# Graph attention on one core: scores and contexts grouped for four graphs, every second slot

### What is the reference?

```python
h = relu(layernorm(x))
q, k, v = h @ Wq + bq, h @ Wk + bk, h @ Wv + bv          # split in 6 heads of 64
scores = q @ k.T / sqrt(64)                              # per graph and head, 128 x 128
probs = softmax(scores + where(adj, 0, -9e15))
out = x + (probs @ v, heads joined) @ Wf + bf
```

### Which lines change?

- In an even slot TensorE makes the scores of four graphs (duos t and t+1) in one row, and right behind them the contexts of four graphs (duos t-3 and t-2); in an odd slot it makes neither. Before, each slot had scores of two graphs and then contexts of two.
- The contexts go to the score banks `ps_s`, so each waits for the masked scores that lay there. The third graph's scores go to the query and key banks, the fourth's to `ps_m`, which waits for the second residual of the slot.
- The contexts of every second duo run one slot later; projections and the residual move from duo t-3 to t-4. Values are made in the duo's own slot.
- VectorE masks all four graphs' scores at the start of the odd slot and takes both low parts of the contexts there. ScalarE takes both high parts of the contexts at the start of the odd slot. The mask holds four graphs and is made every second slot. `pt` has three buffers instead of two.
- No product, split or softmax step is added or left out.

```diff
-LOAD, STATS, NORM, TURN, AHEAD, VALUES = 7, 6, 5, 4, 2, 1
-CONTEXT, LATE = 2, 3
+LOAD, STATS, NORM, TURN, AHEAD, LATE = 7, 6, 5, 4, 2, 4
...
-FIRST, LOOP_END = 4, 56
+FIRST, LOOP_END = 8, 56
# TensorE, in slot(t, k)
+                    if k % 2 == 1 and i == 0:          # qk_tile
+                        wait(pe, masked, 2 * t + 1)
...
+                    if k % 2 == 1:                     # values
+                        wait(pe, masked, 2 * t + 2)
...
+                def scores_of_group():
+                    wait(pe, qk_out, 3 * t + 6)
...
+                    wait(pe, ct_lo_ready, t - 3)
+                    for i in range(2):
+                        score_products(ps_s[:, i, :, :], k // 2, slice(i * NODES, (i + 1) * NODES))
+                    wait(pe, qk_out, 3 * t + 9)
+                    score_products(ps_qk, k // 2, slice(2 * NODES, 3 * NODES))
...
+                    wait(pe, y_ready, 2 * (t - LATE) + 2)
+                    score_products(ps_m, k // 2, slice(3 * NODES, 4 * NODES))
+
+                def contexts(d):
+                    u, ku = t - 3 + d, (k - 3 + d) % RING
+                    if not valid(u):
+                        return
+                    wait(pe, masked, 2 * t + 1 + d)
+                    wait(pe, v_ready, 2 * u + 2)
+                    for i in range(2):
+                        wait(pe, turned[ku % 2][i], 8 * (u - ku % 2) + 16)
+                        last = context_products(ps_s[:, d, i, :], i, ku)
+                    last.then_inc(ct_ps, 1)
...
-                qk_tile(0)
                 qk_tile(1)
-                projection(0)
-                values(0)
-                qk_tile(2)
-                values(1)
-                projection(1)
-                scores(0)
-                scores(1)
-                context(1, t - CONTEXT, (k - CONTEXT) % RING)
-                context(0, t - CONTEXT, (k - CONTEXT) % RING)
+                if k % 2 == 1:                         # behind qk_tile(0), values(0), values(1)
+                    projection(0)
+                    projection(1)
+                    qk_tile(2)
+                else:
+                    qk_tile(2)
+                    projection(0)
+                    projection(1)
+                    scores_of_group()
+                    contexts(0)
+                    contexts(1)
# ScalarE, in slot(t, k)
-                upper_context()
+                if k % 2 == 1:
+                    upper_context(0)
+                    upper_context(1)
                 exponentials(0, 0)
                 qk_upper(0)
                 exponentials(0, 1)
+                v_upper(0)
+                v_upper(1)
                 exponentials(1, 0)
                 qk_upper(1)
                 exponentials(1, 1)
-                v_upper(0)
                 upper_probs(0)
-                norm(0)
-                qk_upper(2)
+                if k % 2 == 1:
+                    norm(0)
+                    qk_upper(2)
+                else:
+                    qk_upper(2)
+                    norm(0)
                 upper_probs(1)
-                v_upper(1)
                 norm(1)
                 upper_h()
# VectorE, in slot(t, k); the order before is in the functions above
+                if k % 2 == 1:
+                    for i in range(2):
+                        masked_scores(i, t - 1, 0)
+                    for i in range(2):
+                        masked_scores(i, t, 1)
+                    maxima(0, t - 1, 0)
+                    lower_context(0)
+                    lower_context(1)
+                    maxima(1, t - 1, 0)
+                    qk_lower(0)
+                    reciprocals(0)
+                    lower_v(0)
                     lower_v(1)
+                    spread()
+                    spread_done()
+                    residual(0)
+                    mean_and_variance()
+                    qk_lower(1)
+                    residual(1)
+                    reciprocals(1)
+                    lower_probs(0)
+                    maxima(0, t, 1)
+                    qk_lower(2)
+                    lower_probs(1)
+                else:
+                    maxima(1, t - 1, 1)
+                    qk_lower(0)
+                    reciprocals(0)
+                    lower_v(0)
+                    lower_v(1)
+                    spread()
+                    spread_done()
+                    qk_lower(1)
+                    mean_and_variance()
+                    reciprocals(1)
+                    lower_probs(0)
+                    qk_lower(2)
+                    residual(0)
+                    lower_probs(1)
+                    residual(1)
```

More of the change, by code:

```diff
@@ L101, in graph_attention @@
         ps_s = ps("ps_s", [128, 2, 2, 512])
-        ps_qk = [ps(f"ps_qk{i}", [128, COLS]) for i in range(2)]
+        ps_qk = ps("ps_qk", [128, 2, COLS])
         ps_m = ps("ps_m", [128, 2, 512])
@@ L201, in load_x @@
                     u, r = t + LOAD, (k + LOAD) % RING
-                    if static and t < FIRST:
+                    if static and t < RING:
                         wait(sp, h_ready, u - RING + 1)
@@ L235, in turn_first @@
-                def turn_first():
-                    if valid(t - 1):
-                        if static:
[L239 to L257, removed]
+                def store(i):
+                    u = t - LATE
+                    if valid(u):
+                        if k % 2 == 1:
+                            wait(sp, parts_lo, 2 * (t - 1) + 1 + i)
+                        else:
+                            wait(sp, y_ready, 2 * u + 1 + i)
+                        sp.dma_start(out_rows[:, bass.ds(2 * u + i, 1), :].rearrange("n g f -> n (g f)"), y[:, i, :]
+                                     ).then_inc(stored[i], 16)
@@ new lines, in turn @@
+                def turn(i):
+                    u, b = t - 1, (k - 1) % 2
+                    if valid(u):
+                        if static:
+                            wait(sp, parts_lo, 2 * u + 1 + i)
+                        sp.dma_start_transpose(pt[:, turned_buffer((k - 1) % RING), i, :, :],
+                                               parts[:, b, i, :, :].rearrange("p a n -> p (a n)")).then_inc(turned[b][i], 16)
+                if not static or t != 1 - TURN:
+                    load_x()
@@ L258, in slot @@
+                load_residual()
                 turn_h()
[L259 to L262, removed]
+                for i in range(2):
+                    store(i)
+                    turn(i)
                 if static and t == 1 - TURN:
@@ L294, in store @@
                                  ).then_inc(stored[i], 16)
+                load_residual(61)
+                store(0, 58)
+                store(1, 58)
                 load_residual(62)
+                turn(0, 61)
                 store(0, 59)
-                turn(0, 61)
                 turn(1, 61)
@@ L302, in ending @@
                 turn(0, 62)
-                turn(1, 62)
                 store(0, 60)
                 store(1, 60)
+                turn(1, 62)
                 turn(0, 63)
+                store(0, 61)
                 turn(1, 63)
-                for u in range(61, DUOS):
+                store(1, 61)
+                for u in range(62, DUOS):
                     for i in range(2):
@@ L367, in score_products @@
                             rows = slice(odd * HEAD, (odd + 1) * HEAD)
-                            last = mm(ps_s[:, i, odd, pair * NODES:(pair + 1) * NODES], a[rows, group, pair, cols],
+                            last = mm(banks[:, odd, pair * NODES:(pair + 1) * NODES], a[rows, group, pair, cols],
                                       b[rows, group, pair, cols], start=n == 0, stop=n == 2)
@@ L379, in context_products @@
                             last = mm(to[rows, at], a[:, ku, i, f:f + HEAD],
-                                      pt[:, ku % 2, i, b + odd * PAIRS + pair, :], start=n == 0, stop=n == 2)
+                                      pt[:, turned_buffer(ku), i, b + odd * PAIRS + pair, :], start=n == 0, stop=n == 2)
                 return last
@@ L420, in projection @@
                         return
[L421 to L430, removed]
+                    wait(pe, ct_lo_ready, u + 1)
@@ L431, in scores @@
+                    wait(pe, v_ready, 2 * t + 1 + i)
+                    if static and u == 0:
+                        wait(pe, w_lo_ready, 4)
+                    projection_product(ps_m[:, i, 0:FEAT], i, k % 2, (proj_ps, 1))
+                def scores_of_group():
                     if not valid(t):
                         return
-                    at = (k % 2) * 2 + i
-                    cols = slice(at * NODES, (at + 1) * NODES)
-                    wait(pe, masked, 2 * (t - 1) + 1 + i)
@@ L477, in ending @@
-            def ending():
[L478 to L482, removed]
-                    score_products(i, u % RING // 2, slice(at * NODES, (at + 1) * NODES))
```

(132 more changed lines are left out.)

261 lines of the change are left out of this document (105 added, 156 removed).

### Where does the old version spend its time?

The page is one execution under the profiler, slowest core; times in us unless marked ns, Lnnn a source line. Parts: engine busy times, 40 slices in busy tenths (PEclk is TensorE's granted clock), DMA queues, the critical chain, the costliest instruction groups (busy, mean ns, idle before and its releaser), DMA issues.

```text
span 942.7 us, 25390 instructions
## 1 busy us (share of the span) xinstructions
PE 910.1 (97%) x8653; PEld 524.2 (56%) x8653; DVE 817.5 (87%) x1307; ACT 763.0 (81%) x2246; POOL 594.8 (63%) x590
## 2 busy tenths in 40 slices
PE   3989999999999999999999999999999999999977
PEld 1545555555555555555555555555555555555544
DVE  5788889988988988988988988998998998897785
ACT  4687888888888888888888888888888888887782
POOL 5466666666766666666666666666666676664462
PEclk9999999999999999999999999999999999999998
DMA  8558977767867867776776776776776786785576
GB/s 242 124 120 152 177 161 175 184 155 168 186 158 173 178 164 168 176 173 165 178 172 162 181 172 159 178 175 154 177 184 149 176 185 155 174 164 135 116 135 143
DMA packets 372992, 156.08 MB, mean 166 GB/s; under 512 B 322137, under 2 KB 372962, under 8 KB 372962
## 3 DMA queue, kind: packets, MB, share of 16 engines
q1 hardware_dynamic: 372944, 155.69, 71.6%
q10 hardware_dynamic: 18, 0.00, 0.0%
HBM read 54.99 MB, written 25.17 MB: 85 GB/s over the span
## 4 chain that ended last, share of the span: by engine, by line
PE 92%; DVE 4%; ACT 2%; DMA 1%; issue 1%; POOL 0%; SPq 0%; POOLq 0%
PE ps_qk L323 39%; PE ps_m L323 38%; PE ps_m L379 7%; PE ps_s L368 7%; ACT s L578 1%; DMA w_raw_k<-in_L_gnn_Wk 1%; DMA pt<-parts 1%; DVE largest L723 0%; DVE parts L870 0%; DVE s L935 0%; DVE s L823 0%; PE ps_s L323 0%; DVE ct_lo L951 0%; DVE q_lo L807 0%; DVE k_lo L807 0%
## 5 line engine op out<-in xcount | busy, mean ns | idle before, releaser
L1096 POOL TENSOR_TENSOR s<-s,inv_sums 128x768 f32<-128x768 f32 x122 | 179.2, 1469 | 172.5 <-DVE inv_sums L815 172.5
L578 ACT ACTIVATE s<-s,neg_max 128x128 f32<-128x128 f32 x732 | 282.7, 391 | 2.7 <-DVE neg_max L832 2.7
L323 PE MATMUL ps_m<-w_hi_v,ht 128*128 128x384 f16 x762 | 206.3, 326 | 0.0
L1087 POOL TENSOR_TENSOR x_res<-x_res,out_bias 128x768 f32<-128x768 f32 x61 | 110.8, 1817 | 111.8 <-DMA x_res<-in_x 111.8
L323 PE MATMUL ps_qk<-ht,w_hi_q 128*128 128x512 f16 x576 | 174.2, 384 | 3.7 <-DVE w_lo_q L716 3.4
L323 PE MATMUL ps_qk<-ht,w_hi_k 128*128 128x512 f16 x576 | 171.4, 379 | 1.6 <-DVE q_lo L807 1.6
L870 DVE TENSOR_TENSOR parts<-s,parts 128x768 f16<-128x768 f32 x122 | 136.3, 1118 | 10.6 <-ACT parts L600 10.6
L578 ACT ACTIVATION_READ_ACCUMULATOR s<-s,neg_max 128x1 f32 x732 | 139.8, 191 | 0.0
L590 ACT ACTIVATE ct_hi<-ps_m 128x768 f16<-128x768 f32 x59 | 47.8, 810 | 107.1 <-PE ps_m L379 107.1
L823 DVE SCALAR_TENSOR_TENSOR s<-ps_s,unscale,mask 128x768 f32<-128x768 f32 x123 | 124.6, 1013 | 4.3
L323 PE MATMUL ps_m<-w_lo_v,ht 128*128 128x384 f16 x381 | 124.2, 326 | 0.0
(11 more groups left out here) (126 smaller groups left out, 1828.2 us busy)
## 6 DMA issues: line engine op xcount, KB each, us to landing
x_in<-in_x SPq DMA_DIRECT2D x64, 384.0 KB, 3.1
x_res<-in_x SPq DMA_DIRECT2D x64, 384.0 KB, 3.4
out<-y SPq DMA_DIRECT2D x120, 192.0 KB, 2.3
adj_in<-in_adj SPq DMA_DIRECT2D x32, 64.0 KB, 2.7
pt<-parts SPq DMA_TRANSPOSE x128, 4.3
out<-x_res SPq DMA_DIRECT2D x8, 192.0 KB, 1.9
ht<-h_parts SPq DMA_TRANSPOSE x64, 3.7
w_raw_q<-in_L_gnn_Wq SPq DMA_DIRECT2D x1, 576.0 KB, 6.0
```

The lines of the kernel that those rows point to most:

```text
L323: last = mm(psum, parts_a[a](i), parts_b[b](i), start=n == 0, stop=n == len(todo) - 1)
L578: last = activation(s[:, b, i, hd, :], s[:, b, i, hd, :], ACT.Exp, bias=neg_max[:, b, i, hd:hd + 1], accum_out=sums[:, b, i, hd:hd + 1])
L1087: nc.gpsimd.tensor_tensor(x_res[:, r, :, :], x_res[:, r, :, :], out_bias[:, :].unsqueeze(1).to_broadcast([128, 2, FEAT]), ALU.add).then_in ...
L1096: nc.gpsimd.tensor_tensor(s[:, b, i, :, :], s[:, b, i, :, :], inv_sums[:, b, i, :].unsqueeze(2).to_broadcast([128, HEADS, NODES]), ALU.mul ...
```

### How fast was the old version?

| what | value |
|---|---|
| median of three runs | 945.0 us |
| the profiled execution | 944.66 us, span 942.7 us |
| granted TensorE clock, mean | 0.993 |
| TensorE busy (PE) | 910.1 us, 97% of the span |
| VectorE busy (DVE) | 817.5 us, 87% |
| ScalarE busy (ACT) | 763.0 us, 81% |
| GpSimd busy (POOL) | 594.8 us, 63% |
| 470 to 528 us: PE, DVE, ACT busy | 58.00, 51.88, 49.27 us of 58.00 |
| 0 to 60 us and 900 to 942.7 us: PE busy | 44.07 us and 30.83 us |
| chain that ended last | PE 92%, DVE 4%, ACT 2%, DMA 1% |
| ScalarE, one each, 508.6 to 522.8 us | high part of probabilities 0.83 us, of values 0.49 us, of h 0.84 us, norm of one graph 0.70 us |
| VectorE, one each, same stretch | low part of probabilities 0.96 us, residual 0.62 us, maxima 0.95 us |

### What happened to the run time?

The edit cost 8.7% of the run time.

The time rises from 945.5 to 1027.6 us (medians of four runs each, 1026.32 to 1029.32 after); the ratio is 1.0872, interval 1.0857 to 1.0888. That is 82 us slower. The forecast was slower too, but 963 us, and its range ended at 977.

A forecast was written before the change was run, and what follows sets the result against it. TensorE was taken to bound the kernel before; the new ring of 28.7 us, 0.65 over two slots, outlasts the saved turns and adds 18 us over 28 pairs to 945.5: 963 us, range 944 to 977.

The forecast's parts named there:

- the ring: Odd slot's last tile, ScalarE, VectorE's masking, contexts, odd slot's tiles: 28.7 us, 0.65 over two slots, adding 18 us.
- six turns of TensorE between shapes: TensorE's turns in two slots become three, 0.10 us each: 0.3 us of 28.04 saved, about 9 us in all.
- the way from ScalarE to the second graph's low part: After the odd slot's last tile: ScalarE's copies, exponentials, norms and h, about 12.1 us, then VectorE's low part, 0.9.
- all handing over: Passing work between engines around the whole ring: some 0.35 us.
- the end: Idle time at the kernel's start and end takes the moved contexts, so nothing was counted there.

### Why the change made the kernel slower, and by more than forecast

**The main cause, shown.** In the kernel before, TensorE ran without a gap at 28.04 us per two slots. With the contexts put into the banks of the scores, they must wait until VectorE has masked those scores, and VectorE masks only after the second residual, behind the low part of the probabilities, behind ScalarE. That closes a ring: the odd slot's last tile on TensorE, 12.5 us of ScalarE, VectorE's low parts, residual and masking, the contexts, and the odd slot's tiles again. The ring takes 30.25 us. One copy of 0.75 us added to ScalarE at the end of each odd slot made the kernel 15.7 us slower, a pair 30.98 us; the same copy at the end of each even slot, where ScalarE is idle 3.45 us, cost 0.5 us. With GpSimd's large operations left out the pair fell to 28.98 us and the kernel from 1027.6 to 983.6 us; with ScalarE's norms and copies of h gone too, to 28.24 and 965.4. Of the 82 us some 60 are the longer ring, 13 the clock, and about 10 the end of the kernel. (In the kernel with a wait of TensorE filled by repeated matmuls, which has no half clock in its loop, 30 pairs took 899.8 us, and before the change 839.5.)

**Right: what the change saves is small.** The forecast counted six turns of TensorE between shapes in two slots becoming three, 0.3 us. With the ring shortened, TensorE's work came to about 27.8 us a pair, 0.2 to 0.3 below 28.04.

**Right: the mechanism and its sign.** The forecast named this ring, in this order, and expected that it would hide the saved turns, with a chance of 0.78 for slower.

**Wrong: the size of the ring.** The forecast summed it to 28.7 us, 0.65 over the old period; it took 30.25, 2.2 over. The step that failed is the way from ScalarE to the second graph's low part: the forecast gave ScalarE 12.1 us, VectorE 0.9 for that low part, and 0.35 to all handing over, as if VectorE stood ready. The second graph's low part did take 0.9. But VectorE came to it 1.05 us after ScalarE's copy was done, since the first graph's low part before it had taken 1.83 us instead of 0.96, with GpSimd's scaling at work on SBUF while it ran. And ScalarE took 12.53 us, since its copy of the odd slot's second graph, 0.97 us after the tile copy instead of 0.58, waited for a scaling that had itself grown from 1.47 to 2.08 us beside a VectorE low part. Without GpSimd's large operations the pair took 28.98 us, ScalarE 12.12, and VectorE started 0.19 us after it: the collisions are 1.27 us of the 1.55 that were missed, and the remaining 0.3 are hand-overs, 0.6 us where 0.35 was summed. The kernel before had shown the sign of it, a low part of 1.30 us where another took 0.96 in the same slot (VectorE, then GpSimd):

```profile
517.02 1.30 DVE L870 TENSOR_TENSOR parts<-s,parts 128x768 f16<-128x768 f32 x1 [0.17 <-ACT parts L600]
```

```profile
516.04 1.47 POOL L1096 TENSOR_TENSOR s<-s,inv_sums 128x768 f32<-128x768 f32 x1 [1.05 <-DVE inv_sums L815]
```

There it lay off TensorE's path. The forecast put a duration read where an operation ran alone into a place where it meets another engine.

**Wrong by omission: the clock and the end.** The forecast took the idle time of TensorE as idle time and no more. The waits of 2.1 us a pair brought stretches of half clock (1.2 GHz) in every third pair, 1.4 us dear each. With the third graph's scores made three times over, 1.0 us more of work in the wait, the clock stayed at 1.00 in the loop and the kernel took 1014.7 us instead of 1027.6. The forecast also counted nothing for the end, on the ground that its idle time takes the moved contexts. It did not: behind the masking of the last group but one, the kernel needed 66.6 us instead of 56.9, with TensorE busy 52.8 of them instead of 45.0. Which products that are, and whether another order at the end would avoid it, no run tells. So 18 us were forecast, all of ring, and some 60 of ring, 13 of clock and 10 at the end came.

**A step of the explanation that fell.** Moving the second residual ahead of the low part was to leave the time unchanged; it took 1113.0 us. The low part then met another operation of GpSimd, its sum of residual and bias, and took 2.19 us, and one wait of 2.55 us put the clock to half in every pair. With one of GpSimd's two scalings left out, the collision moved likewise, and the kernel took 1028.4 us, no less than the 1027.6 with both. By the Trainium skill, page "SBUF — State Buffer", section "Who interferes with whom", a VectorE instruction with two SBUF inputs contends with a GpSimd instruction that reads SBUF, and issue order decides who waits. The traces agree: in the kernel with one scaling left out, the low part that started at 526.37, inside GpSimd's 526.05 to 527.87, took 2.32 us, and the low part of h on GpSimd, issued behind it, took 2.36 us where it takes 1.65 alone.

**Open.** How the idle time of TensorE turns into half clock is not known. The runs show, per pair of slots: 2.1 us in three pieces, the longest 1.26, gave half clock in every third pair; 2.8 us in three pieces, the longest 1.26 again (with the added copy in odd slots), in 8 of 31 pairs, where the changed kernel has 11; 3.4 us with one piece of 2.55, in every pair; 1.1 us in three pieces, or less, never. Whether an order exists in which the masking comes early enough, with all the work in it, stays open too; the one other order that was run, the second residual ahead of the low part, made it later.

### What carries over to other kernels?

When a change gives a result a bank that another engine must first empty, follow the wait round until it comes back to where it began, and compare that ring with the bottleneck's own period; a saving on the bottleneck is worth nothing as long as the ring is longer. Sum the ring with durations read where the operations run side by side as they will, in particular VectorE and GpSimd operations that both read SBUF, and expect a freed GpSimd to collide elsewhere. Then price the idle time that the ring leaves on TensorE at more than its length.

### What did the runs show of the hardware that was not expected?

- More work made the kernel faster: 1.0 us of repeated matmuls in each pair of slots took 12.9 us off, 1027.6 to 1014.7, through the clock (mean 0.973 to 0.995); a pair at full clock stayed at 30.2 us.
- The same amount of VectorE and ScalarE work, with two VectorE operations exchanged, took the mean granted clock from 0.973 to 0.916 and the time from 1027.6 to 1113.0 us. TensorE's waits in a pair went from 2.1 us, the longest 1.26, to 3.4 us, the longest 2.55. Their sum alone does not decide: with 2.8 us, the longest 1.26, half clock came in 8 of 31 pairs, and with 2.1 in 11.
- VectorE's low part of the probabilities lasts until 0.8 us after the end of a GpSimd operation that was ahead of it (0.95 us alone; 1.83, 2.19 and 2.32 us with 1.01, 1.38 and 1.50 us of GpSimd's operation still to run), and GpSimd is held up likewise (1.47 to 2.08 us for a scaling, 1.65 to 2.36 us for the low part of h).
